# A decoder layer with routed experts: reordered routing steps, another PSUM bank for one group's counts, one batch's mixing split between two engines, redistributed slot stores

### Which function is being tuned?

```python
x = x + attention(layernorm(x), Wqkv, Wout)            # 16 heads of 16, rotary, causal
sim = (ctx @ Wq.T) @ (ctx @ Wk.T).T / 16               # 256 x 256 a batch
A = sigmoid(sim) * (sim >= 76th largest of its row)
x = x + (1 - gamma) * layernorm(x) + gamma * (A + A.T) / 2
h = layernorm(x)                                       # 1024 tokens
s = sigmoid(h @ gate_w); 4 of 8 groups, then 6 of 64 experts by s + bias
buf[e, place in e] = h[token], for places under 48     # later rows are dropped
y[token] += w * (silu(buf @ w_gate) * (buf @ w_up)) @ w_down
x = x + y + (silu(h @ ws_gate) * (h @ ws_up)) @ ws_down
```

### What does the change do?

- `STEPS`: group 0's routing steps (`G5 G5 G4`, `P0`, `G4 G8`) come ahead of fillers, from U13 to U43; group 1's (`G14 G4`, `P1`, `G8`) run from D1e2 to U54. Batch 2's D2 stands behind U44. Stores: five after MS3, two after U04, two after U14, two after D1e2, one before D2 of batch 2, seven (of group 1) after D1d3, three after D1e3, two after D2 of batch 3, the rest later. The wait for score products of batch 3 is asked from the sixth store on.
- Group 1's counts leave bank `unit` for `gen`.
- SP's loads of nine pairs of weights, at U52 and U53 before, go to D1b3.
- Batch 2 is mixed as batch 3 was: ScalarE scales the adjacency without waiting for norm ln2, VectorE normalises by two instructions and adds the scaled rows by two more, in place of two fused ones.
- ScalarE's load of the sigmoid table after the attention goes behind batch 2's x3 spread.
- The three memsets go from GpSimd to VectorE, behind its routing.

```diff
@@ -62,9 +62,9 @@
     A1a0 X00 X10 A1b0 X20 A1a1 F12 A1c0 A2a0 X21 A1b1 A2b0 F4 A1c1 A2c0 F8 X30 A2d0 MT0 A1a2 A2a1 F4 A1d0 F12 X31 A1b2
     A2b1 A1a3 A1d1 F5 U00 U10 F4 A2c1 F2 U20 U30 A2d1 A1c2 A2a2 U40 R0 F4 A2b2 U50 F1 A2c2 A1d2 A1b3 MS0 F5 A2d2 F7 MT1
     F11 A1c3 U01 D1a0 A2a3 U11 ME0 F3 U21 F7 U31 F1 D1a1 U41 F6 U51 F5 MS1 A2b3 A1d3 A2c3 ME1 F1 MT2 F5 D1b0 D1c0 U02 F7
-    D1d0 U12 A2d3 D1e0 U22 F5 U32 D20 U42 F1 D1a2 U52 F1 MS2 V0 F1 ME2 MT3 D1b1 F5 D1c1 N0 D3a0 F6 D3b0 H0 F4 U03 D1d1 F3 U13
-    F1 D1e1 F3 U23 G6 U33 D21 U43 G8 F1 U53 MS3 P0 G12 N1 D3a1 ME3 MT4 D1b2 F4 D3b1 Z2 H1 Z1 D1c2 F2 U04 F5 D1d2 F2 U14 F2
-    U24 F3 D1e2 Z2 R1 G14 U34 D22 Z4 F2 U44 G4 F2 U54 P1 ME4 N2 G4 Z3 D1b3 D3a2 F2 D1c3 D1a3 G4 D1d3 D3b2 R2 D1e3 Z4 G4 D23 Z4 G6 N3 G15 P2
+    D1d0 U12 A2d3 D1e0 U22 F5 U32 D20 U42 F1 D1a2 U52 F1 MS2 V0 F1 ME2 MT3 D1b1 F5 D1c1 N0 D3a0 F6 D3b0 H0 F4 U03 D1d1 F3 G5 U13
+    F1 D1e1 F1 G5 U23 G4 U33 P0 D21 G4 U43 G8 F1 U53 MS3 Z5 N1 D3a1 ME3 F1 MT4 D1b2 F2 D3b1 H1 D1c2 F6 U04 Z2 D1d2 U14 Z2 F1 R1
+    G14 D1e2 Z2 U24 F4 U34 G4 U44 P1 Z1 D22 U54 G8 ME4 N2 D1b3 D3a2 D1c3 D1a3 D1d3 Z7 D3b2 R2 D1e3 Z3 G4 D23 Z2 G6 N3 G15 P2
     D3a3 G4 D3b3 G8 Z4 R3 MS4
 """.split()]
 
@@ -76,7 +76,7 @@
         "D3a": ("gen", "x3T"), "D3b": ("gen", "lg"), "X0": ("proj", "QT"), "X1": ("unit", "KT"), "X2": ("unit", "sim"), "A1c": ("proj", "qk"), "D1b": ("proj", "otok"),
         "P": ("gen", "pos")}
 BESIDE = (("D3b", B - 2), ("D3b", B - 1))
-UNIT = (("D1a", B - 1), ("P", 1), ("P", 2))
+UNIT = (("D1a", B - 1), ("P", 2))
 LATE = B - 2
 NORMS = []
 for _st, _b in STEPS:
@@ -409,16 +409,10 @@
                             sp.dma_start(zv[t, :, 0:KE, :], zero[:, :].unsqueeze(1).broadcast_to((P, KE, E))).then_inc(z_zeroed, 16)
                 if (stage, b) in (("A2d", 1), ("A2d", 2)):
                     ring_fill(b - 1)
-                if (stage, b) == ("U5", 2):
-                    filled(sp, "unit", (T_UNITS[-1], 1))
-                    fills(RA, RA + 1, RA + 2)
-                if (stage, b) == ("U5", 3):
-                    filled(sp, "unit", (T_UNITS[-1], 2))
-                    fills(*range(RA - 6, RA))
                 if (stage, b) == ("D1b", 3):
                     filled(sp, "out", (1, 3))
                     sp.wait_ge(adj_row, B)
-                    fills(RA + 3, RA + 4, *range(RA + 6, RP))
+                    fills(*range(RA - 6, RA + 5), *range(RA + 6, RP))
                 if (stage, b) == ("D1e", 3):
                     filled(sp, "proj", ("att", B - 1))
                     fills(RA + 5)
@@ -807,10 +801,12 @@
             def mixing(b):
                 if b == 0:
                     sc.wait_ge(gamma_ready, 1)
-                if b == B - 1:
+                if b >= LATE:
                     filled(sc, "gen", ("onT", b))
-                    emptied(sc, "unit", ("aT", b))
-                    sc.wait_ge(spread_ready, b)
+                    emptied(sc, "unit" if ("D1a", b) in UNIT else "gen", ("aT", b))
+                    sc.wait_ge(spread_ready, LATE)
+                    if b > LATE:
+                        sc.wait_ge(mix_scaled, TPB * (b - LATE))
                     for t in range(TPB):
                         act_fn(mix[:, t, :], adj[:, TPB * b + t, :], ACT.Copy, scale=gam[:, 3:4]).then_inc(mix_scaled, 1)
                     return
@@ -823,6 +819,8 @@
                 if b == B - 1:
                     return
                 spread(x3[:, TPB * b:TPB * b + TPB, :], rows_of(b), "ln3", b).then_inc(x3_ready, 1)
+                if b == LATE:
+                    act_fn(gam[:, 0:1], gam[:, 1:2], ACT.Sigmoid)
 
             def norm_dims(b):
                 filled(sc, "gen", ("xnT", b))
@@ -871,8 +869,6 @@
             def last_outputs(m):
                 if m >= 1:
                     head_outputs(m - 1, 1)
-                if m == B:
-                    act_fn(gam[:, 0:1], gam[:, 1:2], ACT.Sigmoid)
 
             def output_dims(b):
                 filled(sc, "gen", ("onT", b))
@@ -953,7 +949,7 @@
                 if kind != "ln1" and b >= LATE:
                     late = n - NORMS.index(("ln2", LATE))
                     gp.wait_ge(var_late, late + 1)
-                    gp.wait_ge({"ln2": spread_ready, "ln3": x3_ready}[kind], b)
+                    gp.wait_ge(*{"ln2": (spread_ready, LATE), "ln3": (x3_ready, b)}[kind])
                     pool.tensor_tensor(rstd[:, k, :], srs[:, :], cexp[:, 0:1].broadcast_to((P, TPB)), ALU.pow).then_inc(root_ready, 1)
                     return
                 gp.wait_ge(var_ready, n + 1)
@@ -1071,8 +1067,8 @@
                 for _ in range(min(n, len(placements))):
                     done = NT * KE - len(placements)
                     t, k = placements.pop(0)
-                    if done < TPB * KE and done % 2 == 0 and 0 <= done // 2 - 1 < len(T_UNITS) - 1:
-                        filled(gp, "unit", (T_UNITS[done // 2 - 1], B - 1))
+                    if done < TPB * KE and done % 2 == 1 and done >= 5:
+                        filled(gp, "unit", (T_UNITS[(done - 5) // 2], B - 1))
                     gp.wait_ge(place_ready, [t0 <= t < t1 for t0, t1 in GROUPS].index(True) + 1)
                     pool.indirect_dma_start(out=slot_dram, out_offset=bass.IndirectOffsetOnAxis(ap=place[:, t, k:k + 1], axis=0),
                                             in_=rows[:, t, :], in_offset=None, bounds_check=last_slot,
@@ -1086,13 +1082,7 @@
                 if stage in run:
                     run[stage](b)
 
-            place_rows(NT * KE - TPB * KE - (NT * KE - len(placements)))
-            gp.wait_ge(x3_last, 1)
-            filled(gp, "proj", ("att", B - 1))
-            link(pool.memset(xgT, 0.0))
-            link(pool.memset(rowi, FAR))
-            pool.memset(wslot, 0.0).then_inc(moe_pads, 1)
-            place_rows(TPB * KE)
+            place_rows(len(placements))
 
             def scatter(p):
                 gp.wait_ge(y_free, p + 1)
@@ -1100,7 +1090,7 @@
                                         in_=yrow[:, p % NY, :], in_offset=None, bounds_check=last_row,
                                         oob_is_err=False).then_inc(scattered[p % NY], 16)
 
-            gp.wait_ge(mix_scaled, TPB)
+            gp.wait_ge(mix_scaled, TPB * (B - LATE))
             pool.iota(count, pattern=[[1, T]], base=0, channel_multiplier=0, allow_small_or_imprecise_dtypes=True).then_inc(count_ready, 1)
             gp.wait_ge(z_zeroed, 16 * NT)
             for p in range(NS):
@@ -1334,7 +1324,7 @@
                 if b >= LATE:
                     inverse_root("ln2", b)
                 normed(ve, "ln2", b)
-                if b < B - 1:
+                if b < LATE:
                     ve.wait_ge(spread_ready, b + 1)
                     for t in range(TPB):
                         r = res[:, TPB * b + t, :]
@@ -1347,7 +1337,7 @@
                         ends.append(mark(v.tensor_scalar(r, r, grow[:, t:t + 1], shift[:, 1, t:t + 1], ALU.mult, ALU.add)))
                     for t in range(TPB):
                         r = res[:, TPB * b + t, :]
-                        ve.wait_ge(mix_scaled, t + 1)
+                        ve.wait_ge(mix_scaled, TPB * (b - LATE) + t + 1)
                         need(ends[t])
                         end = mark(v.tensor_tensor(r, r, mix[:, t, :], ALU.add))
                     need(end)
@@ -1548,6 +1538,10 @@
                     run[stage](b)
             for _ in routers[NG2 - 1]:
                 pass
+            ve.wait_ge(x3_last, 1)
+            v.memset(xgT, 0.0)
+            v.memset(rowi, FAR)
+            v.memset(wslot, 0.0).then_inc(moe_pads, 1)
             shared_hidden(0)
             shared_hidden(1)
             shared_add(0)
```

### Where does the old version spend its time?

One profiled execution on the slowest core, in us unless ns is written; L12 is line 12 of the kernel. 1 busy time (PEld: TensorE's weight loads), 2 busy tenths in 40 slices (PEclk: granted clock), 3 DMA queues, 4 the chain that ended last, 5 costly groups with the idle time before them and its releaser, 6 DMA issues.

```text
span 311.5 us, 5221 instructions
## 1 busy us (share of the span) xinstructions
PE 229.6 (74%) x1836; PEld 169.6 (54%) x1836; DVE 207.3 (67%) x663; ACT 94.4 (30%) x152; POOL 134.7 (43%) x178
## 2 busy tenths in 40 slices
PE   8881794879798779679566042934399999986994
PEld 3671573777596577458345031323157776653883
DVE  3699999979999989956735665200315443661696
ACT  1453431332445473437432020000002423343000
POOL 2802576723213322124472877787202566564000
PEclk9999599699999999959958655885589999998798
DMA  6509888990439999999249970000596999921994
GB/s 208 184 0 126 101 127 130 118 159 6 64 39 185 397 386 369 310 282 313 94 155 312 310 203 22 21 14 8 110 193 136 261 265 233 281 68 52 381 385 151
DMA packets 36890, 55.78 MB, mean 179 GB/s; under 512 B 6556, under 2 KB 26790, under 8 KB 36864
## 3 DMA queue, kind: packets, MB, share of 16 engines
q1 hardware_dynamic: 31680, 47.75, 60.0%
q10 hardware_dynamic: 768, 3.54, 5.4%
q0 software_dynamic: 4416, 4.15, 4.5%
HBM read 32.93 MB, written 25.17 MB: 186 GB/s over the span
## 4 chain that ended last, share of the span: by engine, by line
PE 32%; another core or an unknown queue 13%; issue 10%; DVE 7%; ACT 5%; ACTq 1%; DVEq 0%
PE unit L696 6%; PE proj L715 3%; PE unit L756 3%; PE outp L671 2%; PE unit L682 2%; PE outp L705 2%; DVE arena L1249 2%; PE proj L596 2%; PE outp L545 1%; ACT arena L866 1%; PE gen L614 1%; PE proj L756 1%; PE unit L532 1%; PE unit L754 1%
## 5 line engine op out<-in xcount | busy, mean ns | idle before, releaser
L1077 POOL DMA_INDIRECT slot_rows<-rows,arena x48 | 48.2, 1005 | 20.5 <-issue 13.6
L1099 POOL DMA_INDIRECT expert_rows<-arena x28 | 28.1, 1004 | 35.9 <-ACT arena L931 30.1
L866 ACT ACTIVATE arena<-unit 128x1024 f32<-128x1024 f32 x24 | 24.5, 1023 | 34.9 <-PE unit L534 34.8
L1249 DVE TENSOR_REDUCE arena<-unit 128x4 f32<-128x1024 f32 (+1 forms) x24 | 28.9, 1212 | 3.6 <-PE unit L521 3.6
L1138 DVE MAX8 arena<-arena 128x8 f32<-128x256 f32 x80 | 30.3, 414 | 0.3
L1143 DVE MATCH_REPLACE8 arena<-arena 128x256 f32<-128x256 f32 x72 | 29.0, 409 | 0.0
L534 PE MATMUL unit<-arena 128*128 128x256 bf16 (+1 forms) x128 | 28.7, 244 | 0.0
L533 PE MATMUL unit<-arena,identb 128*128 128x128 bf16 x128 | 25.5, 220 | 0.0
L532 PE MATMUL unit<-arena 96*128 96x128 bf16 (+1 forms) x96 | 21.7, 247 | 0.6 <-ACT arena L866 0.6
L521 PE MATMUL unit<-arena,identb 128*128 128x128 bf16 x128 | 20.9, 228 | 0.0
L520 PE MATMUL unit<-arena 96*128 96x128 bf16 (+1 forms) x96 | 16.6, 258 | 2.6 <-DVE arena L1249 2.6
(11 more groups left out here) (250 smaller groups left out, 558.7 us busy)
## 6 DMA issues: line engine op xcount, KB each, us to landing
ring<-in_w_gu SPq DMA_DIRECT2D x16, 384.0 KB
expert_rows<-blank SPq DMA_DIRECT2D x8, 768.0 KB, 9.6
arena<-in_w_gu SPq DMA_DIRECT2D x16, 384.0 KB, 7.9
arena<-expert_rows SPq DMA_DIRECT2D x7, 768.0 KB, 9.2
slot_rows<-blank SPq DMA_DIRECT2D x1, 4608.0 KB, 17.4
arena<-slot_rows ACTq DMA_DIRECT2D x12, 288.0 KB
arena<-ring_dn SPq DMA_DIRECT2D x24, 128.0 KB, 4.4
ring_dn<-in_w_dn SPq DMA_DIRECT2D x16, 192.0 KB
```

Source lines behind the costliest of these rows:

```text
L866: act_fn(prob[:, n, :], unit_at((key, b)), ACT.Exp, scale=D ** -0.5).then_inc(unit_free((key, b)), 1)
L1077: pool.indirect_dma_start(out=slot_dram, out_offset=bass.IndirectOffsetOnAxis(ap=place[:, t, k:k + 1], axis=0), in_=rows[:, t, :], in_offs ...
L1099: pool.indirect_dma_start(out=z_dram, out_offset=bass.IndirectOffsetOnAxis(ap=rowi[:, p:p + 1], axis=0), in_=yrow[:, p % NY, :], in_offset ...
L1249: v.tensor_reduce(nmax[:, t, c * u:c * u + c], unit_at((key, b)).rearrange("p (h k) -> p h k", k=n), axis=AX, op=ALU.max, negate=True).the ...
```

### How long did it take before?

| what | value |
|---|---|
| runs, us | 314.87, 312.89, 313.80; median 313.8 |
| profiled execution: its own time | 313.28 us |
| its span in the profile | 311.5 us |
| busy: PE / DVE / ACT / POOL | 229.6 / 207.3 / 94.4 / 134.7 us |
| mean granted TensorE clock | 0.86 of full speed |
| stores L1077 | 48, mean 1005 ns |
| fillers L1138 and L1143 | 80 of 414 ns, 72 of 409 ns |
| exponentials L866 | 24, mean 1023 ns |
| maxima L1249 | 24, mean 1212 ns |

### What did the forecast say?

GpSimd's stores were taken to bound the loop's start. Terms 3.5 + 2.0 + 0.4 + 0.5 + 1.6 - 1.0 = 7.0 us for the last x3; stores end 11 us earlier: 313.3 - 11.1 = 302.2 us, range 297 to 306.

### What happened to the run time?

The edit saved 3.4% of the run time.

The changed kernel takes 301.7 us (median of 10 runs, 299.68 to 303.82) where the kernel before, run beside it, takes 314.3 (10 runs, 309.97 to 323.56). The ratio is 0.966, with a 95% interval of 0.960 to 0.972: faster by 3.4%, some 11 us. The forecast was 302.2. The profiled execution after took 299.93 us, with a span of 298.2.

What follows compares the result with a forecast made beforehand.

Steps and rivals of the forecast that it cites:

- What bounds it: Start of the expert loop hangs on the end of GpSimd's 48 row stores, 1.29 us apiece when back to back.
- Group 0's routing: Earlier routing steps end at 130.2 instead of 134.6, freeing D3a1's transpose and batch 3's scores: 3.5 us, bounds 0 and 3.6.
- Batch 2's mixing: ScalarE scales without waiting for the norm, so U44 and U54's exponentials come earlier: 2.0 us, bounds 0 and 3.3.
- Counts and table: Group 1's counts in the other bank gain 0.4 us; sigmoid table load behind x3's spread gains 0.5, bounds 0 and 1.5.
- Stores between powers: 22 instead of 16 stores out at GpSimd's last power; VectorE's wait for a power shrinks: 1.6 us, bounds -1.3 and 2.3.
- rival (3): Slower: stores slow the attention and the routing of groups 1 and 2 beside them; 319 to 320 us, chance 0.06.
- What it adds: VectorE waits some 2 us for H1, fillers remain: 1.0 us charged at x3's transpose, bounds 0 and 4; weight loads cost 0.
- The loop follows the stores by the same 11.0: Stores end 11 us earlier than 219.6 and the expert loop's start moves earlier by the same 11.0 us.
- rival (2): The shared expert sets the loop's start, keeps its 30 us and moves only by 7.0: 306.3 us, chance 0.16.
- Rival (1): Group 3's routing slows under group 2's stores and gives gain back; stores end at 215.4, 309.1 us, chance 0.14.

Runs made afterwards that it cites:

- group 2's routing first: The kernel after with group 2's whole routing (26 steps and the count) moved ahead of batch 3's mixing, stores regrouped around it: 299.2 us, ratio 0.950.
- H1 first: The kernel after with group 1's sums on GpSimd put ahead of group 0's five stores instead of behind them: 307.6 us.
- run 17: Not a run's label: the words come from "it had run 17 to 18 us", the time the stream of stores had been going.

### Why was the forecast right, step by step?

The time came out 0.5 us from the forecast, but three steps missed: two terms for the last x3 were too good, and what lies between the stores and the loop was taken for fixed and shrank. That the number fits so closely is luck: the last x3 came 2.2 us later than forecast and the stores ended at 209.8 instead of 208.6, and the 4.1 us that nobody forecast ahead of the loop more than made up for it. Between the two profiled executions, from which the sum was made, 13.3 us were gained where it said 11.1.

**What bounds it** held. The loop hangs on the end of the stores, and that on group 2's places and 24 stores behind them: 179.23 to 209.79, 1.29 us apiece. The version with group 2's routing first shows it from the other side.

**Group 0's routing** held: the places end at 129.7 (forecast 130.2), and undoing the step costs 4.1 us (term 3.5).

**Batch 2's mixing**, 2.0 us, came to nothing. Its mechanism, exponentials that stand behind a scaling that waits for the norm, is real before; but in this list they would be late anyway, for scores of TensorE (2.73 us at 149.09). The step reckoned with U54's inputs at the time that the earlier trace rows gave them, and did not ask how late they reach ScalarE under the new stores. One store beside batch 2's mixing took 1.09 us, 0.11 over the usual, and one beside batch 3's 1.36. The Trainium skill (SBUF — State Buffer, "SBUF: two separate sides") has an exclusive lock on the port pair that GpSimd shares with VectorE, taken by VectorE in a two-port mode or with two SBUF inputs. By that rule the prediction allowed 1.5 us at batch 2's mixing; the trace shows 0.11, with a store beside two of its four instructions.

**Counts and table**, 0.4 and 0.5: the bank alone gives nothing measurable; the table load was not tried by itself.

**Stores between powers** is the step that failed, by sign: +1.6 us for the last x3, bounds -1.3 to 2.3. The wait for the last power shrank as said, from 2.3 to 1.01 us. But six more stores beside the last batches' attention cost that chain 3 to 4 us (41.2 to 42.6 against 38.3 with the old places). The loss is in the exponentials, 21.1 us behind group 0's places instead of 16.8, which wait longer for TensorE's scores while stores run; the residual of batch 3 stands as long with either list (5.60 and 5.87 us). It was the mechanism of rival (3), put at a chance of 0.06. Six stores fewer behind the last power give 6.4 us at the other end (30.8 against 37.2), so the move pays nevertheless. The last x3, forecast 7.0 us earlier, came 4.8 earlier.

**What it adds** held in its parts: H1 near 138, VectorE's wait for it 2.0 us (forecast "some 2"), the loads and memsets at nothing. The weights were never waited for.

**The loop follows the stores by the same 11.0** is the other step that failed: it follows by 6.9. In the kernel before the shared expert set the loop's start, as rival (2) said. But rival (2) wanted it to keep its 30 us, and the sum wanted it to keep its distance; both took for a fixed length what was lateness under the stores. Before, VectorE's two sums started at 222.40 and 223.53, 2.8 us behind the last store, and the warming matmuls of 7.1 us stood behind them. After, they start at 208.19, while stores still run, and at 213.18, and the slots' landing ends last. Which edit let the sums through is not shown: with any one of six parts undone (loads, places of the stores, group 0's routing, mixing, bank, memsets) the loop still follows the stores by 6.7 to 7.3 us, and by 8.8 with H1 first. What differs is the stream: before, GpSimd stored from 171.06 to 219.59 with one pause of 1.5 us and one power; after, it had stood 4.45 us ahead of its last 30.6 us of stores.

**Rival (1)**, group 3's routing slow under the stores, did not occur here, but it did in the run with the old places of the stores, where it took 16.8 us. In the kernel after it begins 1.7 us into the stream and is over after 9; before, and in that run, the stream had been going for 15 us when it began.

One thing stays open. Between before and the run with the stores' old places the stretch from group 0's places to the last power fell from 41.7 to 38.3 us. The mixing and the bank, undone under the new stores, account for none of it that can be measured; the order of group 1's routing, the fillers and the table load were not undone one by one.

### What carries over to other kernels?

A stream of small stores is not only GpSimd's own time: ask of each what dependent chain on the other engines runs beside it, and price it from two runs, one with the stores and one without. Here a store cost 1.29 us at the end of the chain and some 0.4 us beside attention on average; the six that the change moved forward cost 3 to 4 us there and gave 6.4 at the end, so the move pays, but about half of what it looks. And a gap behind a long stretch is not a constant to carry over: find out what it consists of before it is added to a sum.

### What did the runs show of the hardware?

Results of TensorE, and VectorE's own semaphores, reach their readers late once GpSimd has stored without a pause for long enough (in the kernel before, after 25 us, VectorE stood 0.74 us for its own instruction just before):

```profile
196.40 0.29 DVE L1469 TENSOR_TENSOR arena<-arena 128x128 f32<-128x128 f32 x1 [0.74 <-DVE arena L1466]
```

The shared expert's two sums give a scale, as the wait from the end of their products (modelled) to their start:

| run | the stream at that time | first sum, us | second sum, us |
|---|---|---|---|
| no stores behind group 1 | none | 0.04 | 0.04 |
| group 2's routing first | resumed 7 to 9 us ago, after a 3.2 us pause | 0.03 | 0.04 |
| the same, one store less | resumed 8 to 10 us ago, after a 2.5 us pause | 0.04 | 0.06 |
| old places of the stores | resumed 4 to 7 us ago, after a 3.1 us pause | 0.03 | 0.03 |
| memsets on GpSimd | resumed 1 to 4 us ago, after a 1.5 us pause | 1.9 | 3.7 |
| no stores up to group 1 | 17 to 18 us without a pause | 2.6 | 9.4 |
| after | 17.5 and 24 us without a pause | 11.4 | 9.6 |
| before | resumed 4.5 and 14 us ago, after a 1.5 us pause | 13.5 | 5.1 |

In the kernels before and after the last held sum starts 3 to 4 us behind the end of the last store's row (223.53 for 219.59, 213.18 for 209.79). It looks like a queue that fills while the stores come faster than they are worked off, and a pause of 2.5 to 3.2 us empties it where 1.5 us does so in part. The length of the stream alone doesn't set the wait: in five more executions (loads, routing, mixing or bank undone, H1 first) it had run 17 to 18 us when the first products ended, and the first sum waited between 6.4 and 13.1 us. That it is a queue, and where, no run here shows; nor what a store of many left-out rows does against one that carries all of them.

The Trainium skill (Perfetto Trace Analysis, "DMA Instruction — SWDGE (GPSIMD)") says that the row of such a store ends when GpSimd has written its last descriptor, while the data moves later. The traces agree. The loads of the slots, which wait for all 48 stores to land, start 1.2 us behind the last row in the kernel after (209.79), and as far behind it before (220.80 for 219.59):

```profile
210.98 2.07 SPq L358 DMA_DIRECT2D arena<-slot_rows  x4
```

So the stores have landed while VectorE's last sum is still held, till 213.18 and, before, 223.53.

The Trainium skill (SBUF — State Buffer, "SBUF: two separate sides") also says that engine ports and DMA ports are apart, so that a DMA can't slow a compute instruction. The windows of the run without early stores agree as to the instructions, 17.53 against 17.42 us for the same 27 of ScalarE; almost all of the 9.5 us lie between them.
